# Row tiles with swapped banks in nine of thirteen aggregates of a graph network

**Trace summary.** One profiled execution on the slowest core, in us unless ns is written; L12 is line 12 of the kernel. 1 busy time (PEld: TensorE's weight loads), 2 busy tenths in 40 slices (PEclk: granted clock), 3 DMA queues, 4 the chain that ended last, 5 costly groups with the idle time before them and its releaser, 6 DMA issues.

```text
span 716.0 us, 9971 instructions
## 1 busy us (share of the span) xinstructions
PE 702.6 (98%) x4230; PEld 533.6 (75%) x4230; DVE 304.9 (43%) x532; ACT 274.7 (38%) x451; POOL 115.4 (16%) x113
## 2 busy tenths in 40 slices
PE   6899999999999999999999999999999999999997
PEld 2368888887656888888665788888855588888886
DVE  4764214324657313331666622242275552134214
ACT  5554213524455412431545432253255442125212
POOL 0262001000336000200036400100023520010000
PEclk9999999999999999999999999999999999999999
DMA  9625000000704200000340700000034000000000
GB/s 342 253 71 210 1 0 1 1 1 5 260 17 183 97 1 1 1 1 0 108 158 16 279 2 1 1 0 1 1 128 141 13 1 0 1 1 1 1 0 31
DMA packets 10396, 41.70 MB, mean 58 GB/s; under 512 B 2416, under 2 KB 2928, under 8 KB 6256
## 3 DMA queue, kind: packets, MB, share of 16 engines
q1 hardware_dynamic: 10352, 41.06, 15.9%
HBM read 38.96 MB, written 2.10 MB: 57 GB/s over the span
## 4 chain that ended last, share of the span: by engine, by line
PE 95%; DMA 3%; DVE 1%; ACT 1%; SPq 0%; issue 0%; DVEq 0%
PE agg L989 69%; PE agg L948 6%; PE agg L866 4%; PE den L866 4%; PE agg L961 4%; DMA raw<-adj_t 3%; PE den L853 3%; PE den L840 2%; PE agg L1006 1%; PE den L879 1%; PE agg L891 1%; PE den L891 0%; DVE a_lo L635 0%; ACT a_hi L456 0%; SPq L300 0%; PE den L1018 0%
## 5 line engine op out<-in xcount | busy, mean ns | idle before, releaser
L989 PE MATMUL agg<-a_hi,stat 128*128 128x512 f32 x1056 | 334.8, 393 | 0.0
L989 PEld LDWEIGHTS agg<-a_hi,stat 128*128 128x128 f32 x1056 | 195.8, 188 | 47.3 <-issue 8.1
L989 PE MATMUL agg<-a_lo,stat 128*128 128x512 f32 x560 | 219.1, 391 | 0.0
L989 PEld LDWEIGHTS agg<-a_lo,stat 128*128 128x128 f32 x560 | 105.1, 188 | 25.0 <-issue 3.2
L491 ACT ACTIVATE work<-agg 128x512 f32<-128x512 f32 x70 | 41.8, 597 | 177.7 <-PE agg L989 177.7
L989 PE MATMUL agg<-a_hi,xstat 128*128 128x512 f32 x256 | 101.1, 395 | 0.0
L989 PE MATMUL agg<-a_lo,xstat 128*128 128x512 f32 x256 | 100.5, 392 | 0.0
L635 DVE TENSOR_TENSOR a_lo<-raw,a_hi 128x2048 fp32r<-128x2048 f32 x32 | 73.0, 2289 | 26.9 <-ACT a_hi L456 26.7
L658 DVE TENSOR_TENSOR work<-den,bias 128x512 f32<-128x512 f32 x32 | 22.2, 692 | 142.1 <-PE den L866 142.1
L415 POOL TENSOR_TENSOR xn<-xn,spare 128x512 f32<-128x512 f32 x16 | 36.0, 2250 | 276.4 <-DVE xstat L641 276.4
L563 ACT ACTIVATE stat<-work 128x512 fp32r<-128x512 f32 x64 | 40.5, 633 | 87.9 <-DVE work L658 87.9
(11 more groups left out here) (86 smaller groups left out, 608.4 us busy)
## 6 DMA issues: line engine op xcount, KB each, us to landing
raw<-adj_t SPq DMA_DIRECT2D x32, 1024.0 KB, 6.7
x_in<-x SPq DMA_DIRECT2D x8, 256.0 KB, 5.6
node_in<-x_feat SPq DMA_DIRECT2D x16, 128.0 KB, 6.4
out<-spare SPq DMA_DIRECT2D x7, 256.0 KB, 2.0
w_whole<-whole SPq DMA_DIRECT2D x1, 352.0 KB, 9.3
bias<-biases SPq DMA_DIRECT2D x1, 352.0 KB, 9.6
work<-weights SPq DMA_DIRECT2D x1, 320.0 KB, 11.9
mk<-mask SPq DMA_DIRECT2D x8, 4.0 KB, 7.2
```

The lines of the kernel that those rows point to most:

```text
L989: ins = nc.tensor.matmul(agg[s][:, cols(h)], stationary[:, c, at], src[s][:, c, cols(h)], start=(c == 0 and i == 0), stop=(c == CH - 1 and ...
```

**Old kernel.**

| | before |
|---|---|
| median of three runs | 718.6 us (717.17 to 718.8) |
| the profiled execution | 717.75 us, span 716.0 us |
| TensorE busy | 702.6 us (98% of the span), 4230 instructions |
| TensorE weight loads | 533.6 us (75%) |
| VectorE busy | 304.9 us (43%) |
| ScalarE busy | 274.7 us (38%) |
| granted TensorE clock | 1.0 of full speed |

**Reference program.**

```python
# shapes: x (8, 1024, 64), adj (8, 1024, 1024), nodemask (8, 1024)
def net0(h):                    # "first network"
    messages = einsum('bij,bjh->bih', adj, h)
    return tanh(concat([h, messages]) @ W1 + b1) @ W2 + b2
def net1(h):
    return einsum('bnm,bmo->bno', adj, h @ weight) + bias
def net2(h):                    # 64 -> 128, three layers, -> 64
    h = h @ W_embed
    for i in range(3):
        h = relu(einsum('bnm,bmk->bnk', adj, h @ Wl[i] + bl[i]))
    return (h @ W_proj + b_proj) * nodemask
def net3(h):                    # 64 -> 128, three layers, -> 64
    for W, b in ((W0, b0), (W1, b1), (W2, b2)):
        h = relu(einsum('bij,bjd->bid', adj, h @ W + b))
    return (h @ Wout + bout) * nodemask
for net in (net0, net1, net2, net3):
    x = layernorm(x + net(x))
```

**Patch.** In nine of the thirteen split aggregates of a pair, each 128-row matmul into one bank becomes two 64-row matmuls into two banks: in the first half of the steps rows 0 to 63 go to bank 0 and rows 64 to 127 to bank 1, in the second half the banks are swapped. Before the second half TensorE waits until the first half is done (`agg_halved`). The lifts and the message layers get the same form, in two phases with one step of the host aggregate between them. The places of the dense layers move. The two banks now end together, so `fill` and the Relu copies are shared between ScalarE and VectorE, a bank each, and wait for the whole aggregate. The aggregate k = 0 moves to half of the other graph's `den`. The final aggregate of the last pair (`last_aggregate`) stays as it is.

```diff
-DENSE_AT = {(k, s): (6, 22) for k in range(8) for s in range(2)}
-DENSE_AT |= {(0, 0): (4, 6), (0, 1): (5, 12), (7, 1): (6, 6), (1, 0): (4, 4), (1, 1): (6, 6), (4, 0): (8, 8), (4, 1): (8, 8)}
-DENSE_AT |= {(k, s): (8, 15) for k in (2, 5) for s in range(2)}
-DENSE_AT |= {(7, 0): (6, 6), (0, 0): (9, 18)}
+DENSE_AT = {(k, s): (24, 24) for k in range(8) for s in range(2)}
+DENSE_AT |= {(0, 0): (4, 6), (0, 1): (5, 12), (7, 1): (6, 6), (1, 0): (5, 5), (1, 1): (6, 6), (4, 0): (8, 8), (4, 1): (8, 8)}
+DENSE_AT |= {(k, s): (11, 16 + 8 * s) for k in (2, 5) for s in range(2)}
+DENSE_AT |= {(7, 0): (6, 6), (0, 0): (9, 24)}
...
+SHARED_K = (3, 4, 6)
+ROW_TILED = ((2, 1), (3, 0), (3, 1), (4, 0), (5, 1), (6, 0), (6, 1), (7, 0), (7, 1))
...
+        def messages(s):
+            return den[1 - s][:, HALF:N]
...
-                            act.wait_ge(a_freed[s], freed * (SLOTS - 1) + (j + 1))
+                            act.wait_ge(a_freed[s], 2 * (freed * (SLOTS - 1) + (j + 1)))
...
+            def take_half(source, s):
+                nc.vector.tensor_scalar(work[s][:, cols(1)], source[s][:, cols(1)], 0.0, None, ALU.max).then_inc(work_ready[s], 1)
...
             def add_msg_bias(k, s, u):
...
-                    dve.wait_ge(msg_done[s], n_msg(k, h, u))
+                    dve.wait_ge(msg_done[s], n_msg(k, 1, u))
...
+            def row_tiles(phase):
+                return ((0, 0), (1, 1)) if phase == 0 else ((1, 0), (0, 1))
+
+            def lift(k, s, u, phase):
+                if phase == 0:
+                    pe.wait_ge(feat_lo_ready, n_fill(k, s, 1, u))
+                    pe.wait_ge(feat_copied, n_fill(k, s, 1, u))
+                else:
+                    pe.wait_ge(lift_halved[s], n_lift(k, 1, u))
+                for i, (wt, src) in enumerate(split_terms(LIFT_W[k])):
+                    for r, h in row_tiles(phase):
+                        ins = nc.tensor.matmul(den[s][:, cols(h)], wt[rows(r), :], src[rows(r), cols(h)],
+                                               start=(phase == 0 and i == 0), stop=(phase == 1 and i == 1))
+                        if i == 1:
+                            ins.then_inc((lift_halved if phase == 0 else lift_done)[s], 1)
+
+            def message(k, s, u, phase):
+                target = agg[s] if k in LIFT_OF else den[s]
+                at = WHOLE_COL[MSG_W[k]]
+                if phase == 0:
+                    pe.wait_ge(work_ready[s], n_work(k, 1, u))
+                else:
+                    pe.wait_ge(msg_halved[s], n_msg(k, 1, u))
+                for i in range(HC):
+                    for r, h in row_tiles(phase):
+                        nodes_at = h * HALF + i * P
+                        ins = nc.tensor.matmul(target[:, nodes_at:nodes_at + P], work[s][rows(r), nodes_at:nodes_at + P],
+                                               w_whole[rows(r), at:at + P], start=(phase == 0 and i == 0), stop=(phase == 1 and i == HC - 1))
+                        if i == HC - 1:
+                            ins.then_inc((msg_halved if phase == 0 else msg_done)[s], 1)
...
-                    ins = nc.tensor.matmul(agg[s][rows(h), 0:HALF], x_in[s][:, c, :], raw[:, c, cols(h)],
+                    ins = nc.tensor.matmul(messages(s)[rows(h), :], x_in[s][:, c, :], raw[:, c, cols(h)],
...
-                    ins = nc.tensor.matmul(agg[s][:, cols(h)], stationary[:, c, at], src[s][:, c, cols(h)],
-                                           start=(c == 0 and i == 0), stop=(c == CH - 1 and i == last))
...
+                    if (k, s) not in ROW_TILED:
+                        ins = nc.tensor.matmul(agg[s][:, cols(half)], stationary[:, c, at], src[s][:, c, cols(half)],
+                                               start=(c == 0 and i == 0), stop=(c == CH - 1 and i == last))
+                        if c == CH - 1 and i == last:
+                            ins.then_inc(agg_done[s], 1)
+                        continue
+                    if half == 1 and c == 0 and i == 0:
+                        pe.wait_ge(agg_halved[s], n_swap(k, s, u))
+                    for r, h in row_tiles(half):
+                        ins = nc.tensor.matmul(agg[s][:, cols(h)], stationary[rows(r), c, at], src[s][rows(r), c, cols(h)],
+                                               start=(half == 0 and c == 0 and i == 0),
+                                               stop=(half == 1 and c == CH - 1 and i == last))
...
             def stage(k, s, u, k0, s0, u0):
...
+                if k0 in LIFT_OF:
+                    lift(k0, s0, u0, 0)
+                    aggregate(k, s, u, first, first + 1)
+                    lift(k0, s0, u0, 1)
+                    aggregate(k, s, u, first + 1, second)
+                    message(k0, s0, u0, 0)
+                    aggregate(k, s, u, second, second + 1)
+                    message(k0, s0, u0, 1)
+                    aggregate(k, s, u, second + 1, None)
+                    return
+                if k0 in MSG_OF:
+                    message(k0, s0, u0, 0)
+                    aggregate(k, s, u, first, first + 1)
+                    message(k0, s0, u0, 1)
+                    aggregate(k, s, u, first + 1, None)
+                    return
```

More of the change, by code:

```diff
@@ L175, in graph_networks @@
         idle_set = sem("idle_set")
+        agg_halved = sems("agg_halved", 2)
+        lift_halved = sems("lift_halved", 2)
+        msg_halved = sems("msg_halved", 2)
         ln_rstd = sems("ln_rstd", 2)
@@ L214, in n_half, with n_swap @@
             return u * 2 + (h + 1)
+        def n_swap(k, s, u):
+            ks = [a for a, b in ROW_TILED if b == s]
+            return 2 * (u * len(ks) + ks.index(k) + 1)
         def n_node_in(s, h, u):
@@ L465, in take_messages, with take_aggregate @@
                     act.wait_ge(agg_done[s], n_agg(0, h, u))
-                    nc.scalar.activation(node_in[h][rows(h), :], agg[s][rows(h), 0:HALF], ACT.Copy).then_inc(node_in_ready, 1)
+                    nc.scalar.activation(node_in[h][rows(h), :], messages(s)[rows(h), :], ACT.Copy).then_inc(node_in_ready, 1)
             def fill(k, s, u):
-                for h in range(2):
[L472 to L479, removed]
+                if s == 1:
+                    act.wait_ge(lift_done[0], n_lift(k, 1, u))
+                elif k == 5:
+                    act.wait_ge(lift_done[1], n_lift(2, 1, u))
+                act.wait_ge(agg_done[s], n_agg(k, 1, u))
+                nc.scalar.activation(feat_hi[:, cols(0)], agg[s][:, cols(0)], ACT.Copy).then_inc(feat_hi_ready, 1)
+                act.wait_ge(feat_hi_ready, n_fill(k, s, 1, u))
+                for h in range(2):
                     nc.scalar.activation(feat_mix[rows(1), cols(h)], feat_hi[rows(0), cols(h)].bitcast(F32), ACT.Copy).then_inc(feat_copied, 1)
-            def take_aggregate(k, s, u, halves=range(2)):
+            def take_aggregate(k, s, u):
                 if (k, s) in ON_RAW:
@@ L488, in take_aggregate @@
                     return
-                for h in halves:
-                    act.wait_ge(agg_done[s], n_agg(k, h, u))
+                act.wait_ge(agg_done[s], n_agg(k, 1, u))
+                for h in range(1 if k in SHARED_K else 2):
                     nc.scalar.activation(work[s][:, cols(h)], agg[s][:, cols(h)],
@@ L554, in finish @@
                     fill(k, s, u)
-                    for h in range(2):
-                        act.wait_ge(lift_done[s], n_lift(k, h, u))
-                        nc.scalar.activation(work[s][:, cols(h)], den[s][:, cols(h)], ACT.Relu).then_inc(work_ready[s], 1)
+                    act.wait_ge(lift_done[s], n_lift(k, 1, u))
+                    nc.scalar.activation(work[s][:, cols(0)], den[s][:, cols(0)], ACT.Relu).then_inc(work_ready[s], 1)
                 else:
@@ L589, in pair @@
                 if more:
-                    take_aggregate(7, 0, u, range(0, 1))
                     split_adj(0, u + 1, u, range(0, 2))
-                    take_aggregate(7, 0, u, range(1, 2))
+                    take_aggregate(7, 0, u)
                     split_adj(0, u + 1, u, range(2, 3))
@@ L601, in pair @@
                         square(0, 0, u + 1, h)
-                    take_aggregate(7, 1, u, range(0, 1))
                     for h in range(2):
@@ L605, in pair @@
                     split_adj(1, u + 1, u, range(0, 1))
-                    take_aggregate(7, 1, u, range(1, 2))
+                    take_aggregate(7, 1, u)
                     split_adj(1, u + 1, u, range(1, 2))
@@ L644, in fill @@
             def fill(k, s, u):
+                if s == 1:
+                    dve.wait_ge(lift_done[0], n_lift(k, 1, u))
+                elif k == 5:
+                    dve.wait_ge(lift_done[1], n_lift(2, 1, u))
+                dve.wait_ge(agg_done[s], n_agg(k, 1, u))
+                nc.vector.tensor_copy(feat_hi[:, cols(1)], agg[s][:, cols(1)]).then_inc(feat_hi_ready, 1)
+                dve.wait_ge(feat_hi_ready, n_fill(k, s, 1, u))
                 for h in range(2):
```

(39 more changed lines are left out.)

**Estimate beforehand.** TensorE, mainly the aggregates' line, was taken as the bound: 19.4 us off, perhaps 2 us more, against 4 us for handovers and swaps and 1 to 2 us for lifts; net 15 to 16 us off, 703 us, 691 to 719 for 8 in 10.

**Outcome.** New time over old: 1.0218, so slower.

| | before | after |
|---|---|---|
| median | 718.7 us (717.17 to 719.04) | 734.09 us (733.68 to 734.37) |
| ratio to before | | 1.0218, 95% interval 1.0200 to 1.0236 |
| span of the profiled execution | 716.0 us | 732.5 us |
| TensorE busy, instructions | 702.6 us, 4230 | 719.2 us, 6358 |
| VectorE, ScalarE busy | 304.9 us, 274.7 us | 340.1 us, 241.8 us |

The page after, part 4, answers to the earlier trace rows. L1025 is the row-tiled aggregate, L1017 the whole-array one.

A forecast was written before the change was run, and what follows sets the result against it.

The forecast's parts named there:

- What bounds the kernel: Whole kernel: TensorE is 95% of the chain that ended last, 69% of it the aggregates' own line.
- the cost of taking both banks only at the end: End of aggregates: the 0.6 us Relu loses its cover behind the second bank, but most of it stays hidden.
- the reading of the pace: Nine aggregates: a second tile covers a 12.5 ns gap at each weight change, 19.4 us off over 1552 steps.
- the doubled weight loads: Row-tiled steps, within the slower case: they pace the array, so steps stay at 227 ns or above.
- the comparison: Aggregates against neighbouring stage: 227 ns a whole-array matmul, 214.5 ns a column-tiled one, the 12.5 ns between read as gap.
- The added costs: Row-tiled stages: 4 us for 48 handovers and 35 swaps, 1 to 2 us for lifts soon followed by their message.
- less 2 us that these layers were to give: Lifts (0.92 us) and message layers (1.78 us): row tiles may save another 2 us there.
- the 1 to 2 us put for it: Lifts followed four steps later by their message: an added cost of 1 to 2 us.
- The way to the other side: Row-tiled steps: gap uncovered or weight loads pace the array, handovers remain, about 724 us; chance of slower 0.18.

**Why the prediction was wrong.**

The forecast was 703 us, 15 us faster; the kernel became 15 us slower, 734.1 us.

**What bounds the kernel** was right: TensorE makes 95% of the ending chain before and after, and no wait for another engine came into it. With the later places of the dense layers and the Relu shared by two engines kept, but all row tiles taken out, the kernel took 720.9 us, and its wide stages lasted 12.68 us as before the change. So the cost of taking both banks only at the end was rightly put low.

**The step that failed** was the reading of the pace: that the 227 ns of a whole-array step hold some 12.5 ns for a change of weights which a second tile in flight covers, 19.4 us over 1552 steps. **The main cause of the outcome is that it covers nothing: a pair of row-tiled matmuls takes 226.7 ns, as long as the whole-array step it replaces, so the change gains nothing on its 1552 steps and has to pay for all it adds: 12.4 us in the stages with row tiles or next to them, and 3.2 us where a dense layer was moved to an odd step.** It was not the common start of the tiles either: with one tile set 70 ns off, far more than the gap, pairs still came every 227 ns. So each tile keeps its own pace, gap included. Nor do the doubled weight loads set the pace: a pair with two loads of 184 ns comes as fast as a step with one of 188 ns, and in the last aggregate whole-array matmuls of 256 columns, each with a load of 188 ns of its own, start 120 ns apart. The Trainium skill, in "TensorEngine Tiling (Array Packing)", section "Key Properties", says that tiles are independent and can load weights and multiply in parallel. The traces agree that two tiles run together (two 64-row matmuls of 393 ns in each 227 ns); they show no faster pace from it where each tile streams as many columns as the whole array did.

The error was in the comparison. The prediction took its gap from a neighbouring stage, whose matmuls come every 214.5 ns. Those are column-tiled matmuls of unrounded fp32 data, and the 227 ns are of rounded data in the whole array: two things differed. The trace before held the check: message layers, fp32 in the whole array with no second tile, take 1.78 us for 16 instructions of 128 columns, 111 ns each, while the last aggregate's whole-array matmuls of rounded data with 256 columns start 120 ns apart. By 256 and 512 columns of rounded data (120 and 227 ns) a column costs 0.42 ns and a matmul 13 ns beside its columns. An fp32 instruction of 512 columns takes a column tile 429 ns, twice as much a column; at that price 111 ns leave, by this estimate, only some 5 ns beside 128 columns. The smaller gap goes with the data, without any tiles. Why the two kinds of data differ, and whether it is the change of weights that makes the gap, was not tried.

**The added costs were named in part and mis-sized**: 5 to 6 us were put for the swaps of banks and for the places where lifts and message layers are put between the steps, less 2 us that these layers were to give. Without row tiles the kernel is 1.75% faster than with them, some 12.6 us. The profiled spans of these two kernels differ by 12.3 us, of which 11.7 us lie in the stages with row tiles or next to them and 0.6 us at the start. The 11.7 us divide, nearly, as follows.

- Message layers: 0.17 us each, 32 of them, 5.5 us, because phase two waits for phase one to land and a single step of 227 ns does not cover the wait. With three steps between the phases a wide stage went from 12.86 to 12.69 us, the stages with message layers gave back 4.9 us, and the kernel took 730.5 us.
- Lifts: 0.47 + 0.23 + 0.59 = 1.29 us with the step between, against 0.92 + 0.23 = 1.15 us; 16 of them, 2.2 us. The same wait in form; this one was not tried apart.
- Changes of form between row-tiled and whole-array aggregates, three in a pair of graphs, not in the sum at all: some 0.2 us each by the starts in the trace, 2.7 us in all. With the layers put back to the whole array inside row-tiled aggregates each wide layer cost 0.41 us more than before the change, and the kernel took 742.9 us. The Trainium skill says in "TensorEngine Tiling (Array Packing)", section "Key Properties", that changing the tiling mode drains TensorE; the 0.41 us for there and back fit that.
- About 1.2 us where a message follows its lift's Relu after four steps, by the trace alone: close to the 1 to 2 us put for it.

The swap of banks in the middle of an aggregate, which a layer stands in front of, shows no wait of its own.

**Not seen at all** was one number of the diff: a dense layer moved from step 4 to step 5 of an aggregate in two column tiles, where 5 cuts a pair. It costs 0.79 us in each of four pairs of graphs, 3.2 us; with the number put back alone the stage returned from 8.74 to 7.95 us and the kernel took 728.6 us.

**The way to the other side** that the prediction gave, a gap that belongs to each tile, is the one that came about; its time, 724 us, was 10 us short by these added costs and the moved dense layer.

**What to carry to other kernels.**

Splitting a matmul of full height into two row tiles streams no column less; expect nothing from it unless a row of the same data type and tile form shows a faster pace, and compare paces only where one thing differs. If row tiles are used with swapped banks, count the waits between phases (one step of 227 ns was too short here, three were enough) and the changes of form (here 0.2 us each way), and keep the layers in between in the tile form of their host. A point where other work is put into a column-tiled loop must not part the two tiles of a pair.

**What the runs showed of the hardware that was not expected.**

- A 64-row matmul of 512 columns, one of two together, lasts 393 ns and returns every 226.7 ns, just as a 128-row matmul alone.
- Going from row tiles to the whole array and back cost 0.41 us for one small layer, although both are TensorE's own work with no other engine in between.
- In the profiled execution of the changed kernel the granted clock of TensorE fell for some 3.4 us near the start, after a wait for the adjacency of 2.40 us, to the lower of its two levels, 1.2 GHz; in the profiled execution before the change, with a wait of 1.37 us there, it stayed at the higher. The windows of the profile after (length, busy time of TensorE, of its weight loads, VectorE, ScalarE and GpSimd, clock, DMA share, GB/s):

```profile
28.00:30.00 2.00, 1.11 (x4) 0.49 (x6) 1.77 (x6) 0.14 (x1) 0.00 (x0) 0.67 0.83 257
30.00:32.00 2.00, 2.00 (x8) 0.27 (x4) 2.00 (x2) 0.00 (x0) 0.00 (x0) 0.50 0.04 13
```

Eight column-tiled instructions took 3.51 us there and 1.94 us before. The fall does not follow from the change alone. The kernel without row tiles shows it too (0.58 between 28.9 and 33.0 us), but the kernel with whole-array layers in row-tiled aggregates and the one with its tiles out of step do not, after waits of 2.24 and 2.20 us at the same place; with the dense layer back after step 4 the clock fell after 1.99 us. So the length of that wait alone does not decide it. By the start of the second graph's second aggregate the changed kernel had lost 1.0 us with the fall, while those two kernels without it were 1.2 and 0.8 us ahead of the kernel before. By this estimate some 2 us of the longer span are the clock at the start.
